# One engine gathers all rows of a graph network, with a wait on rows two groups back

**Profile.** One profiled execution on the slowest core, in us unless ns is written; L12 is line 12 of the kernel. 1 busy time (PEld: TensorE's weight loads), 2 busy tenths in 40 slices (PEclk: granted clock), 3 DMA queues, 4 the chain that ended last, 5 costly groups with the idle time before them and its releaser, 6 DMA issues.

```text
span 8188.8 us, 163518 instructions
## 1 busy us (share of the span) xinstructions
PE 5161.4 (63%) x25651; PEld 3812.5 (47%) x25651; DVE 3318.5 (41%) x7071; ACT 1435.2 (18%) x4686; POOL 5981.2 (73%) x6395
## 2 busy tenths in 40 slices
PE   3444444445344444444687878787787787878787
PEld 2333333334333333333565656555575565656556
DVE  5444444445433333333433333333343333333335
ACT  1000000001000000000432323232242233323233
POOL 6777777776777777777677777777767777777776
PEclk6555555556555555555788887788888788888888
DMA  3222222222222222222244444344334444444443
GB/s 91 41 41 41 42 41 41 41 41 57 45 41 42 41 41 41 41 41 41 51 93 92 92 90 97 85 97 89 86 70 99 87 92 93 95 89 95 89 98 76
DMA packets 342636, 555.10 MB, mean 68 GB/s; under 512 B 218024, under 2 KB 218024, under 8 KB 316968
## 3 DMA queue, kind: packets, MB, share of 16 engines
q0 software_dynamic: 195584, 300.81, 19.0%
q1 hardware_dynamic: 129284, 243.47, 12.0%
q10 hardware_dynamic: 16932, 3.35, 0.3%
HBM read 522.27 MB, written 24.87 MB: 67 GB/s over the span
## 4 chain that ended last, share of the span: by engine, by line
POOL 42%; issue 20%; ACTq 14%; PE 12%; ACT 6%; SPq 3%; DMA 1%; DVE 1%; DVEq 0%; POOLq 0%
POOL rows L427 42%; ACTq L284 8%; ACTq L298 5%; ACT comp L497 4%; PE ps L682 3%; PE ps L660 3%; PE ps L658 3%; SPq L284 2%; SPq L298 1%; PE ps L671 1%; DMA rows<-table,src_sb 1%; ACTq L497 1%; PE ps L744 1%; ACT arena L488 1%; ACT arena L472 1%
## 5 line engine op out<-in xcount | busy, mean ns | idle before, releaser
L427 POOL DMA_INDIRECT rows<-table,src_sb x6112 | 5785.8, 947 | 2060.1 <-issue 1842.5
L639 PE MATMUL ps<-arena,rows 128*98 128x128 f32 (+1 forms) x6096 | 1522.9, 430 | 2119.8 <-DMA rows<-table,src_sb 1374.6
L639 PEld LDWEIGHTS ps<-arena,rows 128*98 128x98 f32 (+1 forms) x6096 | 1267.7, 277 | 2397.8 <-DVE comp L866 2002.4
L881 DVE TENSOR_TENSOR_SCAN arena<-arena,ps 96x512 f32<-96x512 f32 x782 | 997.6, 1276 | 2513.0 <-PE ps L660 2476.4
L866 DVE TENSOR_TENSOR comp<-comp,ps 98x128 f32 (+1 forms) x3128 | 895.0, 286 | 2182.9 <-PE ps L639 1865.1
L682 PE MATMUL ps<-arena 128*96 128x128 f32 x6256 | 1007.0, 313 | 411.4 <-ACT arena L488 408.2
L658 PE MATMUL ps<-arena,we 32*96 32x512 f32 x1564 | 1014.7, 733 | 357.2 <-DMA side<-table 206.5
L660 PEld LDWEIGHTS ps<-ident,rows 128*96 128x96 f32 x6128 | 824.5, 189 | 724.1 <-issue 724.1
L682 PEld LDWEIGHTS ps<-arena 128*96 128x96 f32 x6256 | 868.0, 194 | 470.5 <-issue 408.9
L849 DVE TENSOR_TENSOR arena<-ps,meta 128x512 f32<-128x512 f32 x1564 | 1050.7, 672 | 29.4 <-issue 25.7
L660 PE MATMUL ps<-ident,rows 128*96 128x128 f32 x6128 | 1013.3, 317 | 0.0
(11 more groups left out here) (91 smaller groups left out, 1071.7 us busy)
## 6 DMA issues: line engine op xcount, KB each, us to landing
side<-table SPq DMA_DIRECT2D x10240, 0.4 KB
arena<-flags SPq DMA_DIRECT2D x194, 768.0 KB
side<-table ACTq DMA_DIRECT2D x8192, 0.4 KB
rows<-table,src_sb POOLq DMA_INDIRECT x6112
arena<-in_eat SPq DMA_DIRECT2D x194, 256.0 KB
table<-arena SPq DMA_DIRECT2D x56, 336.0 KB, 2.7
out<-xs SPq DMA_DIRECT2D x13, 336.0 KB
xs<-in_x SPq DMA_DIRECT2D x6, 672.0 KB, 6.0
```

The costliest lines, as they stand in the source:

```text
L427: pool.indirect_dma_start(rows[:, g % RING, j, 0:D], None, tables[r][:, :], bass.IndirectOffsetOnAxis(src_sb[:, c:c + 1], 0)).then_inc(lan ...
L639: m = pe.matmul(ps[0:w, at + k * P:at + (k + 1) * P], got[:, k, 0:w], hot[:, j % HOTS, k, :], start=True, stop=True)
L881: dve.tensor_tensor_scan(run[:, slot % SCANS], fe[0:D, slot // UNIT, q * W:(q + 1) * W], ps[0:D, ROWS + slot % 2 * BANK:ROWS + slot % 2 * ...
```

**Timings so far.**

- time, median of 3 runs: 8177.17 us (8170.75 to 8185.7)
- the profiled execution's own time: 8190.72 us
- its span: 8188.8 us
- POOL busy: 5981.2 us (73%)
- PE busy: 5161.4 us (63%)
- DVE busy: 3318.5 us (41%)
- ACT busy: 1435.2 us (18%)
- gathers by Pool (line 427): 6112, 947 ns each
- single-row transfers issued by SP, by ACT: 10240, 8192
- chain that ended last: POOL 42%, issue 20%, queue of ACT 14%, PE 12%, ACT 6%

**Reference program.**

```python
h = jnp.maximum(_layernorm(x, axis=-1), 0.0)
neigh1 = segment_sum(h[src], dst) * inv_deg
neigh2 = segment_sum(neigh1[src], dst) * inv_deg
x = x + 0.5 * neigh1 + 0.5 * neigh2
h = jnp.maximum(_layernorm(x, axis=-1), 0.0)
def _egnn_conv(x, src, dst, edge_attr, W_msg, W_edge, W_root, b):
    msg = x[src] @ W_msg + edge_attr @ W_edge
    agg = jax.ops.segment_max(msg, dst, num_segments=x.shape[0])
    agg = jnp.where(jnp.isneginf(agg), 0.0, agg)
    return agg + x @ W_root + b
c1 = leaky_relu(_egnn_conv(h, src, dst, edge_attr, W1_msg, W1_edge, W1_root, b1))
c2 = leaky_relu(_egnn_conv(c1, src, dst, edge_attr, W2_msg, W2_edge, W2_root, b2))
return x + c2
```

**Modification.** Pool gathers every group. `side`, its semaphores and the single-row transfers are gone, and `sweeps` is one loop. Before group g, Pool now also waits until group g-2 has landed (`FLIGHT = 2`); the landing semaphores are one set for each round. In round 0 the copies of node ids into `rows` move from DVE to ACT, and in round 1 the node phase copies windows one chunk ahead instead of two. `start_b` gets a buffer of its own.

```diff
-PLAN = {r: {0: (9, 2), 1: (9, 3)} for r in (0, 1)} | {r: {0: (9, 0), 1: (15, 4)} for r in (2, 3)}
+FLIGHT = 2
...
-        side = sb("side", [P, 2, GRP, X])
...
-        landed = [sem(f"rows_landed_slot{k}") for k in range(RING)]
+        landed = {r: [sem(f"rows_landed_{r}_slot{k}") for k in range(RING)] for r in rounds}
...
                 for g in range(GROUPS):
-                    if g in ASIDE[r]:
-                        continue
                     if g >= RING:
-                        pool.wait_ge(used, (g - RING if g - RING not in ASIDE[r] else g - 2 * RING) + 1)
+                        pool.wait_ge(used, g - RING + 1)
+                    if g >= FLIGHT:
+                        h = g - FLIGHT
+                        pool.wait_ge(landed[r][h % RING], (h // RING + 1) * (16 * GRP))
                     for j in range(GRP):
...
+                def stage_ids(i, n):
+                    for j in range(n):
+                        g = i * RING + j
+                        if after(i, 1):
+                            act.wait_ge(picked[0], g - (RING - 1))
+                        act.copy(rows[:, j, :, D + 1], node1[:, bass.ds(i * (RING * GRP) + j * GRP, GRP)]
+                                 ).then_inc(ids_ready, 1)
...
-                            for p in range(min(t * P // TURNS, P), min((t + 1) * P // TURNS, P)):
-                                side_rows(act, r, 1, b, p)
...
+                ahead = 1 if r == 1 else 2
...
-                        windows_of(k + 2, s, starts_of(k + 2))
+                    if not known(k) or k + ahead < CHUNKS:
+                        windows_of(k + ahead, (s + ahead) % 2, starts_of(k + ahead))
...
-                    pe.wait_ge(landed[j], (i - seen.get(j, 0)) * (16 * GRP) + (16 * GRP + came(r, j)))
-                    return rows[:, j]
+                        pe.wait_ge(landed[r][j], i * (16 * GRP) + 16 * GRP)
```

More of the change, by code:

```diff
@@ L50 @@
 W = GRP * P
-TURNS = 14 * RING
-SIDES = {r: {e: (SWEEPS - 1) // span for e, (span, _) in PLAN[r].items()} for r in PLAN}
-ASIDE = {r: {(b + 1) * PLAN[r][e][0] * RING + PLAN[r][e][1]: (e, b) for e in PLAN[r] for b in range(SIDES[r][e])} for r in PLAN}
 TILES = -(-N // P)
@@ L67 @@
 PREP_START = 3
-PREP_ALL = 14
-PREP_MAX = 18
+PREP_ALL = 13
+PREP_MAX = 17
 assert CHUNK * CHUNKS == TILES and CHUNKS % 2 == 0 and RING == 2 * UNIT and UNIT < LAST < RING
-assert min(seat for _, seat in PLAN[0].values()) >= 2 and all(g < GROUPS - 1 for r in ASIDE for g in ASIDE[r])
 assert 6 * COLS <= TILES * D and N < NPAD
@@ L135, in gnn @@
         meta = sb("meta", [P, 3, COLS], BF16)
+        start_b = sb("start_b", [P, COLS], BF16)
         base = sb("base", [1, COLS], I32)
@@ L165, in gnn @@
         assert max(at, at2) <= ARENA
-        start_b, _ = carve(0, [P, COLS], BF16)
         win_c, at = carve(0, [P, 2, CHUNK, X])
@@ L221, in gnn @@
         ranked = sem("ranks_in_psum")
-        side_in = {(r, e): [sem(f"side_rows_landed_{r}_{e}_half{k}") for k in range(2)] for r in rounds for e in PLAN[r]}
-        landed = [sem(f"rows_landed_slot{k}") for k in range(RING)]
+        landed = {r: [sem(f"rows_landed_{r}_slot{k}") for k in range(RING)] for r in rounds}
         fe_in = sems("flags_and_edge_features_in", maxima, 2)
@@ L255, in chunk, with sweeps, numbers @@
             return buffer[:, bass.ds(q * (CHUNK * D), CHUNK * D)].rearrange("p (t d) -> p t d", t=CHUNK)
[L257 to L296, removed]
+        def sweeps(engine, body):
+            body(0, RING)
+            with engine.Fori(1, SWEEPS - 1) as i:
+                body(i, RING)
+            body(SWEEPS - 1, LAST)
+        def numbers(engine, ap):
             return nc.values_load_multi_w_load_instructions(
-                ap, engines=[engine], min_val=0, max_val=most,
+                ap, engines=[engine], min_val=0, max_val=NPAD,
                 skip_runtime_bounds_check_because="ranks are below the count of nodes")[1]
@@ L356, in load_units @@
                     unit(0, u, UNIT)
[L357 to L365, removed]
+                with sp.Fori(1, SWEEPS - 1) as i:
                     for u in range(2):
@@ L369, in load_units @@
                 unit(SWEEPS - 1, 1, LAST - UNIT)
-            side_sums(sp, 0, 0)
             store_table(0)
@@ L377, in _ @@
             sp.dma_start(flags.rearrange("(p k) -> p k", p=P), row_flag).then_inc(s_flags, 16)
-            side_sums(sp, 1, 0)
             store_table(1)
@@ L428, in _ @@
                                                 bass.IndirectOffsetOnAxis(src_sb[:, c:c + 1], 0)
-                                                ).then_inc(landed[g % RING], 16)
+                                                ).then_inc(landed[r][g % RING], 16)
                 pool.wait_ge(folded[r], COLS)
@@ L498, in windows, with extract @@
                                  ).then_inc(folded[r], 1)
-                def extract(i, n, b, upto):
+                def extract(i, n):
                     for j in range(n):
@@ L507, in extract @@
                             windows(g - 2, j - 2)
-                        if b is not None:
-                            t = upto + j
-                            for p in range(min(t * P // TURNS, P), min((t + 1) * P // TURNS, P)):
-                                side_rows(act, r, 1, b, p)
                 if r:
@@ L521, in _ @@
                 act.copy(ids, iota_b[:, :]).then_inc(ids_placed, 1)
[L522 to L534, removed]
+                if r == 0:
+                    sweeps(act, stage_ids)
+                elif r in maxima:
+                    sweeps(act, extract)
                     copy_running(GROUPS - 1, LAST - 1)
@@ L568, in nodes @@
                         windows_of(0, 0, first)
-                        windows_of(1, 1, starts_of(1))
+                        if ahead == 2:
+                            windows_of(1, 1, starts_of(1))
                     if has(k, 0):
@@ L594, in nodes @@
                             stage_rel(k + 1, 1 - s)
-                    if not known(k) or k + 2 < CHUNKS:
-                        windows_of(k + 2, s, starts_of(k + 2))
+                    if not known(k) or k + ahead < CHUNKS:
+                        windows_of(k + ahead, (s + ahead) % 2, starts_of(k + ahead))
                     if r == 1 and has(k, 1):
@@ L615, in _, with sum_windows @@
             for r in range(ROUNDS):
[L616 to L622, removed]
-                    pe.wait_ge(landed[j], (i - seen.get(j, 0)) * (16 * GRP) + (16 * GRP + came(r, j)))
-                    return rows[:, j]
-                def sum_windows(i, n, seen, here):
+                def sum_windows(i, n):
                     w = X if r == 0 else D
@@ L633, in sum_windows @@
                             pe.wait_ge(ids_ready, g + 1)
-                        got = gathered(i, j, seen, here)
+                        pe.wait_ge(landed[r][j], i * (16 * GRP) + 16 * GRP)
                         if after(g, 2):
@@ L638, in sum_windows @@
                         for k in range(GRP):
-                            m = pe.matmul(ps[0:w, at + k * P:at + (k + 1) * P], got[:, k, 0:w], hot[:, j % HOTS, k, :],
+                            m = pe.matmul(ps[0:w, at + k * P:at + (k + 1) * P], rows[:, j, k, 0:w], hot[:, j % HOTS, k, :],
                                           start=True, stop=True)
@@ L647, in sum_windows, with rows_of @@
                                       start=(known(g) and g == 0), stop=last, skip_group_check=True).then_inc(counted, 1)
-                def rows_of(i, g, slot, seen, here):
+                def rows_of(i, g, slot):
                     u, q = slot // UNIT, slot % UNIT
@@ L653, in rows_of @@
                         pe.wait_ge(fe_in[r][u], i * 32 + 32)
-                    got = gathered(i, slot, seen, here)
+                    pe.wait_ge(landed[r][slot], i * (16 * GRP) + 16 * GRP)
                     if after(g, 2):
@@ L659, in rows_of @@
                     for k in range(GRP):
-                        m = pe.matmul(ps[0:D, at + k * P:at + (k + 1) * P], got[:, k, 0:D], ident[:, :],
+                        m = pe.matmul(ps[0:D, at + k * P:at + (k + 1) * P], rows[:, slot, k, 0:D], ident[:, :],
                                       start=False, stop=(k == GRP - 1))
@@ L684, in pick, with max_windows @@
                     m.then_inc(picked[r], 1)
-                def max_windows(i, n, seen, here):
+                def max_windows(i, n):
                     for j in range(n):
                         g = i * RING + j
-                        rows_of(i, g, j, seen, here)
+                        rows_of(i, g, j)
                         if after(g, 1):
@@ L697, in _ @@
                     pe.wait_ge(prep, PREP_ALL)
-                    sweeps(pe, r, sum_windows)
+                    sweeps(pe, sum_windows)
                 else:
@@ L701, in _ @@
                         pe.wait_ge(s_w, 16 * 8)
-                    sweeps(pe, r, max_windows)
+                    sweeps(pe, max_windows)
```

(14 more changed lines are left out.)

**Predicted.** Pool's issue of row gathers, one each 1.25 us, was taken to bound the kernel. 8177 + 100 - 20 + 100 + 5 = 8,362 us; predicted 8,350 us, range 8,225 to 8,520.

**After the run.** Change in run time: +1.9%.

| | before | after |
|---|---|---|
| time, median | 8181.44 us (8 runs, 8161.08 to 8210.25) | 8336.14 us (8 runs, 8326.1 to 8340.68) |
| span of the profiled execution | 8188.8 us | 8341.0 us |
| gathers by Pool | 6112 | 6256 |
| chain that ended last: ACT's queue | 14% | 0% |
| chain that ended last: PE | 12% | 4% |

Both medians are from runs side by side. The kernel became slower: ratio 1.0187, 95% interval 1.017 to 1.0203, or 155 us by the medians and 152 us by the spans.

What follows compares the result with a forecast made beforehand.

Steps and rivals of the forecast that it cites:

- 100 us for the sum rounds: Sum rounds: 40 more Pool gathers in each, at 1.25 us, with nothing to hide them, cost +100 us.
- -20 us in all: Both maximum rounds: 2 x 40 us of added gathers less 50 us of waits taken back in each, -20 us.
- a gather's period as 1.244 us: First maximum round: 946 ns plus 298 ns issue gap per gather, leaving some 63 us of waits in the round.
- The wait two groups back: Free in sum rounds; in maximum rounds a quarter of 782 groups land 5.5 us behind, costing some 100 us.
- The limit of 5.0 us: Pool spends 5.0 us on group g-1, so a landing less than 5 us behind its last gather costs nothing.
- the loads of segment flags and edge features: Maximum rounds: these loads share the engines with gathers, whose landings were 3.5 us at one end and 7.06 us elsewhere.
- the 5 us: Moved id copies and the later window copies of the second round cost +5 us.
- The rival to the forecast: All 6,256 gathers: period falls from 1.25 to 1.21 us, -250 us, at best about 7,980 us; faster given 0.04.

**Why the prediction was right on the whole, and which term was off.**

**The main cause.** The kernel is bound by Pool starting gathers one after another, 1.25 us each, and the change gives Pool 144 more. In the two sum rounds nothing was gained in return: they grew by 49.2 and 50.7 us for 40 gathers each, 99.9 us of the 152 us by which the profiled span grew. The other 50 us came from the two maximum rounds, where the new wait for rows that land late cost 76 us and the move by itself gave some 25 back. The forecast had 2 x 40 x 1.25 = 100 us for the sum rounds. With all gathers on Pool but without the new wait the kernel took 8250.81 us against 8182.78 before, and with Pool taking only those of the maximum rounds, again without the wait, it took 8155.36 us; the 95 us between these two are the 80 gathers of the sum rounds.

**The maximum rounds, what the move brings.** The forecast set 64 more gathers (80 us) against 100 us of waits for PE that would go with the late side rows, -20 us in all. Giving Pool only these 64 gathers, with no new wait, made the kernel 27.4 us faster (ratio 0.9964, 0.995 to 0.9978), and Pool's waits for PE above the plain gap, 53 and 52 us in the two rounds before, went to nothing. Right in sign, size and cause. The waits came from the side rows, those that SP and ACT fetched one at a time: PE stood for them five times in each round, 101.8 us in the stretch from 4200 to 6000 us of round 2 and up to 21.1 us at once, while the ring of eight slots filled up behind it. Two small misreadings nearly cancelled. The forecast took a gather's period as 1.244 us, by sharing 416.0 us of gaps among all 1,398 gathers, though some of their gaps stand under PE's label; the period is 1.251 us, and so the waits in a round were 53 us and not 63. But it took only 50 of them back, and all 53 went.

The Trainium skill, DMA: Bandwidth & Descriptors, section "Issuing engines are not separate DMA queues", says that issuing from several engines saves only the issuing sequencer's time, since all transfers share the same DMA engines. The trace agrees for the sum rounds, where SP and ACT took 80 gathers' worth of issue off Pool and 99.9 us came back as cost when they stopped. In a maximum round the same saving, 40 us, was more than eaten by the 53 us of Pool's waits that those rows caused.

**The wait two groups back: the term that was off.** The prediction took a quarter of the 782 groups of the maximum rounds to land 5.5 us behind, each costing 0.5 us, some 100 us. The mechanism was right and the size was too large. In the trace after the change 117 gathers have a gap above 0.34 us, all in the maximum rounds, and the parts above the plain gap make 75.7 us: fewer delays than the 195 assumed, and longer ones, 0.65 us each. The limit of 5.0 us, below which a landing was to cost nothing, was wrong as well. Landings are counted from the start of the last gather of their group, and one such case shows what room there is. The timeline of the kernel after, start us, duration us:

```profile
4386.47 0.32 SPq L310 DMA_DIRECT2D arena<-flags  x1
...
4386.88 0.38 SPq L312 DMA_DIRECT2D arena<-in_eat  x1
...
4388.28 0.94 POOL L380 DMA_INDIRECT rows<-table,src_sb  x1 [0.30 <-issue]
...
4393.29 0.95 POOL L380 DMA_INDIRECT rows<-table,src_sb  x1 [0.30 <-issue]
...
4395.04 2.02 PE L599 MATMUL ps<-arena,we 32*96 32x512 f32 x2 [5.56 <-DMA rows<-table,src_sb]
4395.76 0.94 POOL L380 DMA_INDIRECT rows<-table,src_sb  x1 [1.52 <-DMA rows<-table,src_sb]
```

and the same spot in its chain that ended last:

```profile
4388.28 6.71 DMA rows<-table,src_sb
4394.99 0.02 issue
4395.02 0.02 POOLq L377
4395.03 0.72 issue
4395.76 0.94 POOL rows L380
```

The last gather of a group starts at 4388.28, the four of the next group follow, and the gather that has to wait could have started at 4388.28 + 5 x 1.25 = 4394.53. Its rows landed 6.71 us after 4388.28, Pool came on 0.77 us after that, and 1.22 us were lost. So a landing may take 6.25 - 0.77 = 5.5 us, not 5.0. The trace tells the landing of 3,320 of the 6,256 gathers, only 388 of them in the maximum rounds; the median is 2.5 us in both kinds of round, and the longest, 9.3 us, is the first gather of round 2, beside the first loads.

That the term came out near its size is in part luck. Against the true limit of 5.5 us, the landings of 5.5 us on which it was built would have cost nothing; the late ones took about 5.5 + 0.65 = 6.1 us, and they were fewer. The range was wide as well: 8,225 to 8,520 us holds even the 8250.81 us of the kernel without the wait.

**Where late landings come from.** The forecast named the loads of segment flags and edge features, 1 MB per four groups. In this trace every one of the 117 long gaps lies 7.3 to 11.7 us behind the issue of such a pair of loads, and a pair is issued every 20 us. With the loads after the first two pairs of a round cut to a sixteenth (the wait two back kept, the maxima then of stale data), only two long gaps were left, both beside whole loads, and the kernel stood 64.9 us above the one before, where it stands at 68.0 us with no wait at all. With the wait moved to the group three back, at 10 us, it took 8252.62 us, +69.8 us. So the wait costs by late landings alone, and not by its instruction. The Trainium skill, DMA: Bandwidth & Descriptors, section "Queues, rings and completion order", says that each DMA engine takes turns between its queues a packet at a time, so a gather's packets queue among those of a load. The trace agrees in outcome, with landings of 6.7 us beside a load against a median of 2.5; no row here shows the single packets.

**The sum.** The terms +100, -20, +100 and +5 made 185 us and 8,362 us, and 8,350 us was given; measured were 8336.14 us, +155. By the traces the terms are +99.9 for the sum rounds, 80 - 105 = -25 for the move in the maximum rounds, +76 for the wait, and +2.3 outside the gathers, together 153 against 152.2 by the spans. By the runs the wait is 85 to 87 us, 155 less the 70 or 68 us of the kernels whose wait is three back or absent; the difference to 76 is within what the two ratios leave open, some 13 us each. The later window copies of the second round, taken for part of the 5 us, left the stretch from its last gather to the next round's first at 119.7 us against 118.4.

**The gathers' own period.** The rival to the forecast was a gather period that falls to 1.21 us when some 18,000 small transfers go. It did not move: 1.2513 us in round 1 before (1907.0/1524) and 1.2517 after (1957.7/1564), and 1.249 to 1.251 us in the median of every round of all seven traces. With the loads of the maximum rounds small, so that the cores moved 43 instead of 90 GB/s, it was 1.251 as well (1956.2/1564).

**What the wait costs depends on what stood there before.** Added to the kernel before alone, the wait cost 42.8 us (8225.54 us); added once all groups were Pool's, 85 to 87 us. In the first case Pool's waits for PE in round 2 fell from 53 to 14 us while its waits for landings rose to 51: one wait took in part the other's place. The forecast did not speak of this.

**What to carry to other kernels.**

Where one engine starts transfers at a fixed pace and has no idle time, each start moved onto it costs its full period, here 1.25 us, and each start taken off it gains that only as long as the consumer doesn't stand for what the other engines bring: compare the period saved with the waits of the consumer, stage by stage, as here the same helpers gained 50 us in a sum round and lost about 14 in a maximum round. The fastest kernel measured, 27.4 us below the one before, kept them in the sum rounds alone. A wait on transfers n groups back is free as long as a landing is quicker than the n groups take to issue; judge it by the slow landings beside other loads (6.7 us here, against a median of 2.5), and one group more of distance removed the cost here. When reading waits, take off the plain gap first: in the whole span of the kernel after, 229.8 us of "waits" for landings over 535 gathers held only 68 us of lost time (229.8 - 535 x 0.303).

**What the runs showed that was not expected.**

The granted clock of TensorE in round 0 is recorded as 1.00 of full speed (2.4 GHz) in one kernel and 0.50 (1.2 GHz) in another that differ only in Pool's wait, and nothing else moved. Busy time by window, first of the kernel with the wait three groups back, then of that with no wait:

```profile
200.00:1900.00 1700.00, 828.07 (x3060) 599.15 (x3060) 763.36 (x2046) 67.08 (x340) 1284.92 (x1363) 1.00 0.19 39
```

```profile
200.00:1900.00 1700.00, 828.90 (x3063) 599.95 (x3064) 763.17 (x2044) 67.13 (x340) 1285.09 (x1362) 0.50 0.19 39
```

PE's busy time is the same to 0.1% at both levels, and so is the length of the round, 1957.1 and 1957.2 us. PE's ends are modelled, but the start of the engine that waits for it is not. The timeline of the kernel with the wait three back, granted clock 1.00:

```profile
1001.35 2.02 PE L580 MATMUL ps<-arena,rows 128*98 128x128 f32 x8 [2.58 <-DVE arena L789]
...
1003.99 1.54 DVE L806 TENSOR_TENSOR comp<-comp,ps 98x128 f32 x4 [2.37 <-PE ps L580]
```

and of that with no wait, granted clock 0.50:

```profile
1000.47 2.02 PE L577 MATMUL ps<-arena,rows 128*98 128x128 f32 x8 [2.54 <-DVE arena L786]
...
1003.11 1.55 DVE L803 TENSOR_TENSOR comp<-comp,ps 98x128 f32 x4 [2.34 <-PE ps L577]
```

DVE starts 2.64 us behind the first matmul in both. The starts of the matmuls of this line, which are not modelled, lie 213 ns apart in the median in both. In the maximum rounds, where the granted clock is recorded as 1.00 too, eight matmuls take half as long (kernel after, 5002 to 5011 us):

```profile
5002.04 1.11 PE L601 MATMUL ps<-ident,rows 128*96 128x128 f32 x8
...
5003.32 1.04 PE L623 MATMUL ps<-arena 128*96 128x128 f32 x8
```

So the granted clock in the records of one of the two round 0 traces can't be that at which PE ran, and the missing short stretches speak against the record of 1.00. The times bear it out: of ten executions of the kernel after, five have a recorded mean clock of 0.67 and took 8322 to 8343 us, and five have one of 0.79 and took 8326 to 8341 us. The Trainium skill, TensorE: Matmul & The Clock Gate, section "Seeing it yourself", warns that the recorded events of the clock gate on trn2 have been seen to be unreliable; this case's trace agrees.

Pool's pace is even: with no wait in the way a whole maximum round of 1,564 gathers took 1952.2 us four times and 1952.0 us twice, in three kernels.
